# A factorization machine over 50,000 features: x converted from int32 to bfloat16 by the DMA instead of by ScalarE

**Trace summary.** The page is one execution under the profiler, slowest core; times in us unless marked ns, Lnnn a source line. Parts: engine busy times, 40 slices in busy tenths (PEclk is TensorE's granted clock), DMA queues, the critical chain, the costliest instruction groups (busy, mean ns, idle before and its releaser), DMA issues.

```text
span 537.0 us, 6748 instructions
## 1 busy us (share of the span) xinstructions
PE 373.8 (70%) x1556; PEld 140.2 (26%) x1581; DVE 441.0 (82%) x756; ACT 375.5 (70%) x206; POOL 0.2 (0%) x4
## 2 busy tenths in 40 slices
PE   3766777677767777776777677767777776777683
PEld 1322222222222222222222222222222222222232
DVE  6699878887888788878878887888788878888885
ACT  5766776777677767777776777677767777777783
POOL 0000000000000000000000000000000000000000
PEclk9998999999999999999999999999999999999997
DMA  8999999999999999999999999999999999999990
GB/s 345 408 425 419 417 423 420 420 419 420 421 420 418 420 421 421 418 421 420 419 421 421 420 418 421 421 421 419 420 421 421 419 421 420 420 419 421 420 348 5
DMA packets 36822, 217.90 MB, mean 406 GB/s; under 512 B 4272, under 2 KB 4400, under 8 KB 12240
## 3 DMA queue, kind: packets, MB, share of 16 engines
q1 hardware_dynamic: 36816, 217.83, 98.5%
HBM read 217.81 MB, written 0.00 MB: 406 GB/s over the span
## 4 chain that ended last, share of the span: by engine, by line
DMA 87%; ACT 9%; issue 1%; SPq 1%; DVE 1%; PE 0%; ACTq 0%; DVEq 0%
DMA x_int<-x_t 87%; ACT x_bf L225 9%; SPq L154 1%; DVE top_of_row L376 0%; SPq L157 0%; PE acc_hm L448 0%; ACTq L223 0%; DVE xv L363 0%; DVE low_sb L361 0%; PE acc_lc L449 0%; ACT mid_sb L235 0%; DVE top_bits L311 0%; ACTq L224 0%; PE count_ps L465 0%; DVE row_wide L378 0%
## 5 line engine op out<-in xcount | busy, mean ns | idle before, releaser
L225 ACT CAST x_bf<-x_int 128x2048 bf16<-128x2048 int32 (+1 forms) x200 | 371.7, 1860 | 151.7 <-DMA x_int<-x_t 150.9
L424 PE MATMUL acc_hm<-x_bf,w_bf 128*128 128x512 bf16 x767 | 231.9, 384 | 153.6 <-ACT x_bf L225 139.7
L311 DVE TENSOR_TENSOR top_bits<-top_bits,x_bf 128x2048 uint16<-128x2048 uint16 (+1 forms) x200 | 240.2, 1201 | 16.2 <-ACT x_bf L225 0.9
L424 PE MATMUL acc_lc<-x_bf,w_bf 128*128 128x512 bf16 x745 | 224.6, 381 | 0.1
L424 PEld LDWEIGHTS acc_hm<-x_bf,w_bf 128*128 128x128 bf16 x768 | 60.2, 98 | 290.7 <-ACT x_bf L225 228.5
L424 PEld LDWEIGHTS acc_lc<-x_bf,w_bf 128*128 128x128 bf16 x768 | 75.5, 98 | 92.0 <-issue 2.2
L277 DVE CAST w_bf<-v_raw 128x512 bf16<-128x512 f32 x48 | 20.5, 427 | 66.7 <-DMA v_raw<-v_main 66.7
L289 DVE TENSOR_TENSOR w_bf<-v_rest,w_bf 128x512 bf16<-128x512 f32 x48 | 33.2, 693 | 0.0
L282 DVE TENSOR_REDUCE v_sum<-v_sq 128x8 f32<-128x512 f32 (+1 forms) x49 | 33.2, 677 | 0.0
L278 DVE TENSOR_TENSOR v_sq<-v_raw 128x512 f32<-128x512 f32 x48 | 32.9, 685 | 0.0
L280 DVE TENSOR_TENSOR v_rest<-v_raw,w_bf 128x512 f32<-128x512 f32 x48 | 32.9, 685 | 0.0
(11 more groups left out here) (34 smaller groups left out, 19.2 us busy)
## 6 DMA issues: line engine op xcount, KB each, us to landing
x_int<-x_t SPq DMA_DIRECT2D x192, 1024.0 KB, 19.0
v_raw<-v_main SPq DMA_DIRECT2D x48, 260.0 KB, 16.9
x_int<-x_t SPq DMA_DIRECT2D x6, 512.0 KB, 13.8
x_int<-x_t SPq DMA_DIRECT2D x2, 160.0 KB, 10.8
v_raw_tail<-v_tail SPq DMA_DIRECT2D x1, 227.5 KB, 19.2
g_sb<-g_bias SPq DMA_DIRECT2D x1, 0.5 KB, 19.6
out<-y_sb SPq DMA_DIRECT2D x1, 4.0 KB, 1.4
```

Of the source, the lines that this page charges most:

```text
L225: nc.scalar.copy(x_bf[k][0:rows, 0:width], x_int[k][0:rows, 0:width]).then_inc(x_converted, 1)
L311: nc.vector.tensor_tensor(top, top, x_bf[k][0:rows, 0:width].bitcast(U16), ALU.max).then_inc(x_checked, 1)
L424: mm = nc.tensor.matmul(acc[h][:, :], cols, x_bf[k][:, at:at + BANK], start=start, stop=False)
```

**Old kernel.**

| what | value |
|---|---|
| time, median of 2 runs | 538.82 us (538.35 to 539.29) |
| span of the profiled execution | 537.0 us |
| TensorE matmul (PE) | 373.8 us busy, 70% |
| VectorE (DVE) | 441.0 us busy, 82% |
| ScalarE (ACT) | 375.5 us busy, 70% |
| GpSimd (POOL) | 0.2 us busy |
| DMA, the hardware queue | 217.83 MB, 98.5% of 16 engines' span |
| HBM read | 217.81 MB, 406 GB/s over the span |
| granted TensorE clock, mean | 0.991 of full speed |

**Task.**

```python
r_x: int32 (1024, 50000), values 0 or 1
L0_rec_V: float32 (50000, 64); L0_rec_bias: float32 (50000, 1); L0_rec_g_bias: float32 ()

xf = x.astype(V.dtype)
xv = xf @ V
sum_sq = jnp.sum(xv * xv, axis=-1)
sq_sum = xf @ jnp.sum(V * V, axis=-1)
second_order = 0.5 * (sum_sq - sq_sum)
linear = g_bias + xf @ bias
return linear + second_order[:, None]
```

**Modification.** All loads of x are issued by GpSimd instead of SyncE, from int32 in memory to the bfloat16 buffers of the matmul, so that the DMA converts. A load waits until the products and the check of the chunk that had the buffer before are done. TensorE and VectorE wait for the arrival of each buffer instead of for the cast. SyncE still loads v. The casts of ScalarE are gone. The second pass, which doesn't run here, keeps its int32 loads and its own casts.

```diff
-        x_landed = [sem(f"x_landed{s}") for s in range(BODY_CHUNKS)]
+        x_arrived = [sem(f"x_arrived{s}") for s in range(BODY_CHUNKS)]
-        x_converted = sem("x_converted")
...
                         load_v(v_landed, body, s)
-                    if not first:
-                        sp.wait_ge(x_converted, (body - 1) * BODY_CHUNKS + k + 1)
-                    load_x(x_landed, body, k)
...
-            for c in range(CHUNKS, ALL_CHUNKS):
-                sp.wait_ge(x_converted, c - BODY_CHUNKS + 1)
-                load_tail(x_landed, c)
-
             sp.wait_ge(y_ready, 1)
...
+        @block.gpsimd
+        def _(pool):
+
+            for c in range(ALL_CHUNKS):
+                k = c % BODY_CHUNKS
+                if c >= BODY_CHUNKS:
+                    pool.wait_ge(chunk_summed, c - BODY_CHUNKS + 1)
+                    pool.wait_ge(x_checked, c - BODY_CHUNKS + 1)
+                if c < CHUNKS:
+                    pool.dma_start(x_bf[k][:, :], x_main[c, :, :]).then_inc(x_arrived[k], 16)
+                    continue
+                h, t, n, rows = TAIL_CHUNKS[c - CHUNKS]
+                cols = slice(h * BANK, (h + 1) * BANK)
+                if rows == P:
+                    pool.dma_start(x_bf[k][:, 0:n * BANK].rearrange("p (t b) -> p t b", b=BANK),
+                                   x_full[:, t:t + n, cols]).then_inc(x_arrived[k], 16)
+                else:
+                    pool.dma_start(x_bf[k][0:rows, 0:BANK], x_last[:, cols]).then_inc(x_arrived[k], 16)
...
         @block.scalar
         def _(act):
-            def convert(body, k, first, width=CHUNK * BATCH, rows=P):
-                done = body * BODY_CHUNKS + k
-                act.wait_ge(x_landed[k], (body + 1) * 16)
-                if not first:
-                    act.wait_ge(chunk_summed, done - BODY_CHUNKS + 1)
-                    act.wait_ge(x_checked, done - BODY_CHUNKS + 1)
-                nc.scalar.copy(x_bf[k][0:rows, 0:width], x_int[k][0:rows, 0:width]).then_inc(x_converted, 1)
-
-            for k in range(BODY_CHUNKS):
-                convert(0, k, True)
-            with act.Fori(1, BODIES) as body:
-                for k in range(BODY_CHUNKS):
-                    convert(body, k, False)
...
-            for c in range(CHUNKS, ALL_CHUNKS):
-                _, _, n, rows = TAIL_CHUNKS[c - CHUNKS]
-                convert(c // BODY_CHUNKS, c % BODY_CHUNKS, False, n * BANK, rows)
-                if c == HALF_0_AFTER:
-                    move_mid(0)
+            move_mid(0)
             move_c(0)
...
-            def check(c, k, width=CHUNK * BATCH, rows=P):
-
-                dve.wait_ge(x_converted, c + 1)
+            def check(body, k, width=CHUNK * BATCH, rows=P):
+                c = body * BODY_CHUNKS + k
+
+                dve.wait_ge(x_arrived[k], (body + 1) * 16)
...
-            def multiply(c, k, s, j0, first):
-
-                pe.wait_ge(x_converted, c + 1)
+            def multiply(body, k, s, j0, first):
+                pe.wait_ge(x_arrived[k], (body + 1) * 16)
...
-                pe.wait_ge(x_converted, c + 1)
+                pe.wait_ge(x_arrived[c % BODY_CHUNKS], (c // BODY_CHUNKS + 1) * 16)
```

More of the change, by code:

```diff
@@ L320, in body_steps @@
                         k = s * PER_GROUP + q
-                        check(body * BODY_CHUNKS + k, k)
+                        check(body, k)
                         if q == 0 and not (last and s == BODY_GROUPS - 1):
@@ L354, in check_tail @@
                 _, _, n, rows = TAIL_CHUNKS[c - CHUNKS]
-                check(c, c % BODY_CHUNKS, n * BANK, rows)
+                check(c // BODY_CHUNKS, c % BODY_CHUNKS, n * BANK, rows)
             def square(h):
@@ L438, in body_products @@
                         pe.wait_ge(w_ready, body * BODY_GROUPS + s + 1)
-                    multiply(body * BODY_CHUNKS + k, k, s, k % PER_GROUP * CHUNK, first and k == 0)
+                    multiply(body, k, s, k % PER_GROUP * CHUNK, first and k == 0)
             def multiply_tail(c):
                 h, t, n, rows = TAIL_CHUNKS[c - CHUNKS]
-                pe.wait_ge(x_converted, c + 1)
+                pe.wait_ge(x_arrived[c % BODY_CHUNKS], (c // BODY_CHUNKS + 1) * 16)
                 for j in range(n):
```

**Forecast.** The prediction took the loads to bound the kernel, with the DMA engines always busy at 420 GB/s. Its sum was 538.8 - 1.1 (last cast) + 2 (GpSimd's later start) = 540 us, range 500 to 635.

**Outcome.** Change in run time: -1.1%.

The changed kernel takes 533.25 us (533.12 to 533.39, 2 runs) against 538.82 us, 5.57 us or 1.0% less. The estimated ratio is 0.9885, with a 95% interval of 0.9867 to 0.9904, in which the quotient of the two medians, 0.9897, lies too. Measured again on another occasion the changed kernel took 533.23 us beside 539.27 us, with an estimated ratio of 0.9891 (0.9875 to 0.9908). It is 1.0 to 1.2% faster, clear of the noise and inside 2%.

What follows compares the result with a forecast made beforehand.

Steps and rivals of the forecast that it cites:

- That the loads bound the kernel: Steady stretches: 16 DMA engines always busy at 420 GB/s, 2.65 us per chunk with its share of v; other engines need less.
- ScalarE's 9% of the chain: One cast per body between a landing and the next load; removing it gives nothing back, as seven more loads stand queued.
- Buffers came free later: Buffers free after product and check, up to some 5 us later, against 19 us a load stays queued; queue stays filled.
- That the stream keeps its pace because the bytes read stay the same: Load stream: bytes read stay at 217.8 MB, only those written for x halve; no gain in the sum.
- all-or-nothing case: If written bytes set the 420 GB/s, VectorE's 441 us sets the pace, ending near 470 us; faster by over 2%: 0.19.
- The last cast: End of the kernel: the last cast, 1.05 us, is saved, entered as 1.1 us in the sum.
- A late start by GpSimd: Start of the kernel: GpSimd's first transfer may come 1 or 2 us later than SyncE's; 2 us added.
- The strongest way to slower: DMA conversion or GpSimd's transfer writing exceeds 2.65 us a chunk; at 3.0 us about 603 us; slower by over 2%: 0.43.

**Why the prediction was wrong.**

The kernel was forecast at 540 us, that is without a gain; it took 533.25 us, 5.57 us (1.0%) less than the 538.82 us before. The main cause is that x's loads write half as many bytes. This made the stream of loads, which bounds the kernel, slightly faster. A body (eight chunks of 1 MiB of x and two groups of v, loaded 24 times over) took 21.10 us instead of 21.23 us, 3.25 us in all, and the loads of the tail took 8.13 us instead of 9.33 us. Together that is 4.45 us of the 5.7 us by which the profiled span fell.

**That the loads bound the kernel** was right, and so was that ScalarE's 9% of the chain would not be saved. In the chain of work that ended last a cast stood once in each body between a landing and the next load, but the loads queued behind it kept the DMA engines full meanwhile. Buffers came free later, after product and check, and that was rightly held harmless: five or six loads were queued when a chunk began, against six before, and the DMA engines stayed full. ScalarE's busy time fell by 371.6 us, and the span by 5.7 us. Putting 184 casts of the old size back on ScalarE, with nobody waiting for them, left the changed kernel at 533.14 us beside 533.23 us.

**That the stream keeps its pace because the bytes read stay the same** was the step that failed. The forecast named the halved writes only as an all-or-nothing case, in which VectorE's 441 us would set the pace and the time would be near 470 us. It turned out between the two. With half the bytes written, a chunk without v beside it took 2.459 us instead of 2.485 us, so 426 GB/s read instead of 422. That it is the writes was shown by taking the other differences one by one. With the same loads issued by GpSimd but int32 written as int32, the kernel took 539.20 us and a body 21.25 us. With a conversion that writes four bytes per element, int32 to float32, it took 539.59 us and a body 21.23 us; a chunk alone took 2.471 us there, but a group of v 0.74 us instead of 0.68 us, so that the body gained nothing. With only v's loads in GpSimd's queue it took 539.84 us. Only the kernels that wrote two bytes per element had a shorter body, 21.10 us, and 20.96 us with v's loads in the same queue as x's. The number of loads queued isn't the cause: with six queued, as before the change, a chunk of the changed kernel took 2.469 and 2.462 us in two profiled runs. How the narrower writes shorten a load inside the DMA engines isn't shown.

The Trainium skill ("DMA: Bandwidth & Descriptors", section "Where 436 GB/s comes from") puts the ceiling of 435 GB/s at the 16 ports through which the DMA engines write the buffers. If bytes written through these ports alone set the pace, halving them would have brought far more than 0.6% a body. The trace bears it out only so far: 422 GB/s read and written before is near that figure, but after the change 213 GB/s are written and the reads stop at 426 GB/s, so something that the halved writes leave as it was, such as the bytes read or the number of rows, holds the stream as well; which one isn't shown.

**The tail** had no term in the sum. Between the landing of the last whole chunk and that of the last full tail piece passed 9.33 us before and 8.13 us after the change. The other kernels that wrote four bytes per element took 9.36 us (int32 by GpSimd's queue), 9.50 us (converted to float32) and 9.80 us (only v by GpSimd), and the changed kernel, again and with idle casts on ScalarE, 8.12 and 8.13 us. So this 1.2 us too goes with the width written and not with the queue.

**The last cast** was forecast to save 1.1 us, and did. From the landing of the last full tail piece to the last product it is 2.20 us before (524.35 to 526.55) and 1.10 us after (519.90 to 521.00).

**A late start by GpSimd** was forecast to cost 2 us, an estimate that no row stood behind, and cost nothing. The first loads of x were issued at 1.22 us before and at 1.25 us after. The first product began at 9.32 us before and at 9.33 us after, both times released by VectorE's split of v. First the kernel before, then the changed one:

```profile
1.22 2.02 SPq L154 DMA_DIRECT2D x_int<-x_t  x4
...
9.32 1.04 PE L424 MATMUL acc_hm<-x_bf,w_bf 128*128 128x512 bf16 x2 [9.32 <-DVE w_bf L297]
```

```profile
1.25 4.54 POOL L218 DMA_DIRECT2D x_bf<-x_t  x8 [0.79 <-POOLq L522]
...
9.33 1.03 PE L419 MATMUL acc_hm<-x_bf,w_bf 128*128 128x512 bf16 x2 [9.33 <-DVE w_bf L292]
```

The 2 us that were added for it and the 4.45 us of faster loads are nearly the whole miss.

**The strongest way to slower** was that the conversion in the DMA, or GpSimd's issuing beside a VectorE that is 82% busy, would take more than 2.65 us a chunk. With the conversion a chunk and its share of v took 2.64 us (a body of 21.10 us over eight). An issue took 0.53 us, and GpSimd sat idle 392.6 us waiting for free buffers. (The 603 us named for it at 3.0 us a chunk counted 17 us of start and end; 538.8 us less 195 chunks of 2.65 us leaves 22 us, which makes some 607 us.) The Trainium skill ("SBUF — State Buffer", section "SBUF: two separate sides") warns that loads issued by GpSimd can wait for their descriptors while VectorE runs certain copies. In this kernel, with 96 casts of v's float32 to bfloat16 on VectorE of some 0.42 us each, no loss shows: the DMA engines stayed full, and full-width loads by GpSimd and by SyncE gave the same body to 0.02 us.

**What to carry to other kernels.**

Where the loads bound the kernel and the DMA engines are full, an engine's busy time can vanish without a trace in the time; look at how many loads stand in the queue behind the one that the chain names. In this stream the bytes written counted beside the bytes read, but little: halving them gave 0.6% on a body and 13% on the short tail here. Before an all-or-nothing forecast on which side of a transfer limits it, allow for a mixed one, and give the last stage its own term.

**What the runs showed of the hardware.**

- A conversion during the load costs nothing in the stream's time, though a single row takes longer. A row of 8 KiB took 314 ns in the mean unconverted, 324 ns when converted to bfloat16 and 329 ns when converted to float32. More rows overlapped meanwhile (16.2 in flight on 16 engines unconverted, 17.0 and 17.2 converted), and the body was not longer.
- Both queues did equally well for unconverted loads of 1 MiB: 21.23 us a body with all loads by SyncE, and 21.25 us with x's loads by GpSimd.
- The tail's loads, with rows of 2 KiB, showed a slow patch where all bytes were written. In one stretch of 2 us (517 to 519) the reads fell from some 390 to between 268 and 289 GB/s with all DMA engines busy, and the same patch stands in the run with int32 by GpSimd (256 GB/s at its lowest) and in the other two that wrote four bytes per element. With half the bytes written the changed kernel's reads held some 406 to 412 GB/s up to the last microsecond of the tail. Where v's loads stood in x's queue as well, the reads of the tail fell too, to between 312 and 380 GB/s from 512.5 to 516 us, but fewer loads were queued there. Why isn't shown.
